# Mamba-2 block and octonion feed-forward on one core: a 32-byte fill ahead of the gate buffer

## The diff under test

One more buffer of 8 float32 values (32 bytes) in each partition is made just ahead of gbuf. Nothing reads or writes it. All buffers made after it begin 32 bytes later.

```diff
         oscale = sb("oscale", [P, 3])
         oth = sb("oth", [P, 2, 3])
         asum = sb("asum", [P, 3])
+        sb("line_fill", [P, 8])
         gbuf = sb("gbuf", [P, 2, SEQ])
```

## The program it belongs to

```python
x = hidden_states                                    # (2, 512, 512): 1024 tokens
h = x + mamba2(rmsnorm(x, ln1_w))                    # in-projection, conv, scan over chunks of 128, out-projection
mlp = silu(rmsnorm(h, ln2_w) @ gate_w.T) * (rmsnorm(h, ln2_w) @ up_w.T) @ down_w.T   # inner width 1792
x = layernorm(x + h + mlp)
g, u = oct_linear(x, w_gate), oct_linear(x, w_up)    # 8 octonion parts, 170 (padded to 176) wide each
x = layernorm(x + oct_linear(silu(g) * u, w_down))
```

## Where the time went without the edit

| what | value |
|---|---|
| median of 3 runs | 514.68 us (513.94 to 514.72) |
| profiled execution, its own time | 512.86 us |
| its span | 510.8 us, 6048 instructions |
| granted TensorE clock, mean | 0.997 |
| PE busy | 495.8 us (97%), 2229 matmuls |
| PEld (weight loads) busy | 392.4 us (77%) |
| DVE, ACT, POOL busy | 222.6, 156.7, 182.3 us |
| DMA | 31.63 MB, mean 62 GB/s |

### Its profile

The page is one execution under the profiler, slowest core; times in us unless marked ns, Lnnn a source line. Parts: engine busy times, 40 slices in busy tenths (PEclk is TensorE's granted clock), DMA queues, the critical chain, the costliest instruction groups (busy, mean ns, idle before and its releaser), DMA issues.

```text
span 510.8 us, 6048 instructions
## 1 busy us (share of the span) xinstructions
PE 495.8 (97%) x2229; PEld 392.4 (77%) x2229; DVE 222.6 (44%) x356; ACT 156.7 (31%) x251; POOL 182.3 (36%) x178
## 2 busy tenths in 40 slices
PE   6999999998999999999999999999999999999995
PEld 6978766665678888888888888888788888888884
DVE  4778995889851111111111163222776221122453
ACT  6558745242231121212112152223113423322000
POOL 5426698679441130302113031111323343333110
PEclk9999999999999999999999999999999999999998
DMA  8220252000005523214152324330000000000111
GB/s 308 109 83 6 78 171 82 1 0 1 1 0 151 155 73 87 89 55 141 25 145 63 92 74 134 86 88 5 1 1 0 1 0 1 0 1 1 63 41 62
DMA packets 32470, 31.63 MB, mean 62 GB/s; under 512 B 15552, under 2 KB 25792, under 8 KB 32448
## 3 DMA queue, kind: packets, MB, share of 16 engines
q1 hardware_dynamic: 32448, 31.34, 20.1%
HBM read 27.06 MB, written 4.26 MB: 61 GB/s over the span
## 4 chain that ended last, share of the span: by engine, by line
PE 82%; DVE 6%; issue 4%; POOL 4%; ACT 2%; DMA 1%; SPq 0%; POOLq 0%; DVEq 0%; ACTq 0%
PE ps L768 18%; PE ps L770 18%; PE ps L769 18%; PE ps L1042 8%; PE ps L1043 8%; PE ps L1074 3%; PE ps L1072 3%; DVE xn L1088 1%; POOL RH L420 1%; DVE yg L1242 1%; PE ps L776 1%; DMA xr<-x_rows 1%; POOL RL L422 1%; DVE AL L1315 1%; DVE S L1229 1%
## 5 line engine op out<-in xcount | busy, mean ns | idle before, releaser
L768 PE MATMUL ps<-AH,WH 128*128 128x512 f32 (+1 forms) x320 | 124.9, 390 | 0.9 <-DVE AL L296 0.9
L770 PE MATMUL ps<-AH,WL 128*128 128x512 f32 (+1 forms) x320 | 122.6, 383 | 0.0
L769 PE MATMUL ps<-AL,WH 128*128 128x512 f32 (+1 forms) x320 | 122.2, 382 | 0.0
L512 POOL TENSOR_TENSOR WL<-wraw,WH 128x1024 fp32r<-128x1024 f32 x18 | 43.2, 2400 | 156.7 <-ACT WH L687 122.3
L1287 DVE TENSOR_TENSOR hraw<-gbuf,ps 128x512 f32 (+1 forms) x28 | 19.2, 687 | 125.3 <-PE ps L770 125.3
L768 PEld LDWEIGHTS ps<-AH,WH 128*128 128x128 f32 x320 | 60.1, 188 | 14.7 <-issue 1.7
L770 PEld LDWEIGHTS ps<-AH,WL 128*128 128x128 f32 x320 | 60.1, 188 | 13.8
L1042 PE MATMUL ps<-AH,GU 128*128 128x512 f32 (+1 forms) x184 | 70.6, 388 | 0.0
L1043 PE MATMUL ps<-AL,GU 128*128 128x512 f32 (+1 forms) x184 | 70.2, 385 | 0.0
L769 PEld LDWEIGHTS ps<-AL,WH 128*128 128x128 f32 x320 | 60.1, 188 | 12.9 <-issue 0.2
L521 POOL TENSOR_TENSOR FL<-gbuf,FH 128x512 fp32r<-128x512 f32 x22 | 28.5, 1296 | 52.2 <-ACT FH L749 52.2
(11 more groups left out here) (148 smaller groups left out, 689.6 us busy)
## 6 DMA issues: line engine op xcount, KB each, us to landing
wraw<-w_stream SPq DMA_DIRECT2D x25, 512.0 KB, 3.7
GU<-gu_table SPq DMA_DIRECT2D x64, 88.0 KB, 3.4
out<-xr SPq DMA_DIRECT2D x8, 256.0 KB, 2.0
xr<-x_rows SPq DMA_DIRECT2D x3, 512.0 KB, 6.6
oraw<-oct_raw SPq DMA_DIRECT2D x1, 1056.0 KB, 9.9
wraw<-w_out SPq DMA_DIRECT2D x2, 512.0 KB, 3.4
DN<-dn_table SPq DMA_DIRECT2D x32, 32.0 KB, 2.0
gu_table<-tpos SPq DMA_DIRECT2D x2, 352.0 KB, 3.2
```

The lines of the kernel that those rows point to most:

```text
L512: pool.tensor_tensor(WL[:, slot, :], wraw[:, slot, :], f(WH[:, slot, :]), ALU.subtract).then_inc(w_lo, 1)
L768: pe.matmul(out_ap, sH, mH, start=start, stop=False)
L769: pe.matmul(out_ap, sH, mL, start=False, stop=False)
L770: return pe.matmul(out_ap, sL, mH, start=False, stop=stop)
```

## Timing with the edit

The kernel now needs 0.98% less time.

| | before | after |
|---|---|---|
| median | 514.31 us (4 runs, 513.49 to 514.72) | 508.84 us (4 runs, 507.84 to 509.82) |
| ratio | | 0.9902, 95% interval 0.9886 to 0.9919 |
| profiled execution, its own time | 512.86 us | 508.72 us |
| its span | 510.8 us | 506.9 us |

What follows compares the result with a forecast made beforehand. The prediction took TensorE to bound the kernel, with PE at 82% of the chain. Some 1,530 matmuls giving back 7 ns each, 10.7 us, would bring 514.7 us to 504 us, range 500.5 to 515.5.

Steps and rivals of the forecast that it cites:

- TensorE bounds it, and only the distance between two starts can matter: Whole kernel: PE holds 82% of the chain, AH/AL multiplies 70%, without waits inside stages; no instruction is added or removed.
- Not the offset costs, but two operands with different ones: Matmul stages: operands with different offsets past 64 bytes take 234 ns a step, octonion down with equal ones 227 ns.
- The change gives all of them the same [offset]: AH, AL and the weights behind gbuf: all get the same offset against 64 bytes, so matmuls give back 7 ns each.
- the forecast's own rule: Matmul stages: two operands with different offsets against multiples of 64 bytes cost time, 234 ns against 227 ns.
- 1,530 matmuls at 7 ns, 10.7 us: AH/AL matmuls: 70% of 510.8 us is 358 us, some 1,530 at 234 ns; 7 ns each gives 10.7 us.
- The rival: Octonion down: its 227 ns come from moving DN's eight short runs; time stays at 514.7 us; within 0.2%, chance 0.38.
- The way to the slower side: Octonion down alone changes, to 234 ns: its 31 us grow by 1 us, to 515.7; slower by over 0.2%, chance 0.10.

## Afterwards

### Why the prediction was right in kind and half off in size

The cause of the gain is the distance in the partition row between the stationary and the moving operand of each matmul: in the stages of the table below the matmuls started 226.7 to 227.2 ns apart where it is a multiple of 256 bytes, and 228.9 to 234.2 ns at the five other remainders modulo 256 that were run. The boundary of 64 bytes that the change aims at is not the cause. With all operands 32 bytes past that boundary, but as far from each other as after the change, the kernel took 508.03 us, as fast as the changed kernel's 508.84. With all weights on the boundary and AH and AL 32 bytes past it, so that the distance is that of the kernel before, it took 513.82 us, no faster than before. With a fill of 96 bytes, which makes the distance a multiple of 256 in every large stage, it took 504.38 us. Traffic of other engines is not the cause: the 314 matmuls of gate/up during which no VectorE, ScalarE or GpSimd instruction ran went from 233.4 ns apart before to 228.7 after the change and 226.7 with the fill of 96 bytes, and in octonion gate/up, which went from 233.3 to 228.9 and 227.2 ns, the DMA share was 0.00. The table has the start of the stationary operand minus that of the moving one, modulo 256, and behind the colon the mean distance between matmul starts. The remainders are no readings of a trace but differences of the addresses that the built program of each run gives its buffers. In the kernel before AH begins at byte 32,896 of the partition row, FH at 70,688, WH at 78,880, WOH at 140,576, GU at 160,800 and DN at 205,856. So WH lies 45,984 bytes behind AH, 179 times 256 and 160 more, and DN 135,168 behind FH, 528 times 256. A fill ahead of gbuf moves all of these but AH by its own size, a fill ahead of xr moves all of them, and the slices that the matmuls read step by multiples of 256 bytes. The small buffers take 928 bytes, 29 times 32, as the forecast assumed. xr, AH and AL lie 16,384 bytes apart, but begin 128 bytes past a multiple of it, which changes no difference.

| kernel | in-projection, gate/up | down | octonion gate/up | octonion down | time |
|---|---|---|---|---|---|
| before | 160: 233.3 ns | 96: 234.2 | 160: 233.3 | 0: 226.8 | 514.31 us |
| AH and AL moved, weights with them | 160: 233.3 | 96: 234.2 | 160: 233.3 | 0: 226.8 | 513.82 |
| fill of 32, the change | 192: 229.0 | 64: 233.3 | 192: 228.9 | 0: 226.7 | 508.84 |
| the same, and all of it 32 further | 192: 229.0 | 64: 233.3 | 192: 228.9 | 0: 226.7 | 508.03 |
| the change, with DN as one run | 192: 229.0 | 64: 233.3 | 192: 228.9 | 0: 226.7 | 507.36 (one run) |
| fill of 224 | 128: 233.1 | 128: 233.1 | 128: 233.2 | 0: 226.8 | 512.74 |
| fill of 96 | 0: 227.2 | 0: 226.9 | 0: 227.2 | 0: 226.7 | 504.38 |
| fill of 352 | 0: 227.2 | 0: 226.9 | 0: 227.2 | 0: 226.7 | 505.20 (one run) |

The kernel before was run again beside the others: it took 514.43 us beside the rows of 513.82, 508.03, 507.36 and 504.38 us, and 513.48 beside the fills of 224 and 352. In the column of the in-projection and gate/up the two are pooled; at remainder 0 gate/up alone took 226.8 ns and the in-projection 228.6 to 228.8.

- "TensorE bounds it, and only the distance between two starts can matter": right. The same instructions ran, at the same clock in the matmul stages, and 613 instead of 602 matmuls fitted into 140 us of gate/up. The forecast took the absence of waits inside the stages from the chain's shares, which cannot show it; the timeline of the kernel before does, where only three distances inside gate/up are above 245 ns (321, 314 and 318).
- "Not the offset costs, but two operands with different ones": right as to the first half: what counts is one operand against the other. But "different" has to be counted modulo 256, as the next step shows. The hint was already in the profile before: octonion down, both of whose operands are in the group that is moved together, ran at 227 ns while the others ran at 233 to 234.
- "The change gives all of them the same [offset]": this step failed. It counted the offset modulo 64. Counted modulo 256, as the runs want it, the operands still lie 64 bytes from a match after the change. That 32 bytes gained anything was luck by the forecast's own rule: a fill of 224 bytes also makes the operands agree modulo 64, and modulo 128 too, and the kernel took 512.74 us with 233 ns in these stages, against 513.48 before. The change happened to leave a remainder of 192, one that costs 229 ns. A fill of 96 bytes closes that gap; gate/up, down and octonion gate/up then run at 227 ns and the kernel takes 504.38 us, what was forecast for the change.
- "1,530 matmuls at 7 ns, 10.7 us": the count was near, the 7 ns were not: this is the term that was mis-sized, since 1,536 matmuls gained 3.6 ns on average. In-projection and gate/up gained 4.3 ns on 864 matmuls of 512 columns, 3.7 us; octonion gate/up 4.4 ns on 336, 1.5 us; down 0.9 ns on 336, 0.3 us. The sum is 5.5 us, and the medians differ by 5.5 us (514.31 to 508.84); so close an agreement is partly luck, as the runs of each kernel spread over 1.2 to 2.0 us, and the 0.8 us of the in-projection in that sum cannot be seen in the length of its stage: in the profiled execution after, the granted clock fell there, to a mean of 0.57 over 4 us. The out-projection, 96 matmuls more, went from 233.9 to 233.3 ns, under 0.1 us. Down gets so little because in it the operands have changed roles: there the activations are stationary and the weights move, so the same 64 bytes count with the other sign, 64 instead of 192, and cost 233.3 ns instead of 229.0.
- The rival, that the 227 ns of octonion down belong to its eight short runs, was wrong: with DN laid out as one run of 512 values the stage stays at 226.7 ns. The way to the slower side, that octonion down loses its speed when it moves, was wrong too: both its operands moved together, onto the boundary, and it stayed at 226.7 ns.

The weight loads do not show the effect: the load of 128 columns ahead of the matmuls that multiply AH with WH in the in-projection and gate/up is shown 188 ns long before (remainder 160), 189 after the change (192), 189 with the fill of 224 bytes (128) and 188 with the fill of 96 (0), while the distance between matmul starts there is 233.3, 229.0, 233.1 and 227.2 ns. No stage's mean distance came below 226.7 ns.

What stays open: the runs show that the distance between the operands sets the price, but not which part of the memory or of the engine makes it so. Only the remainders 0, 64, 96, 128, 160 and 192 were run. And the out-projection took 229.4 ns at remainder 0 (233.9 ns in the kernel before), 2 ns above the others. The trace of the fill of 96 bytes tells where these 2 ns sit: there the first twelve distances after any break in the stream average 230.2 ns in the in-projection, 230.0 in gate/up, 229.1 in down and 229.5 in octonion gate/up, and from the thirteenth on 226.7 in all four. The out-projection runs in groups of twelve matmuls between transposes and scan work, so it has nothing but such first ones. Why a stream begins slower was not tried.

### What to carry to other kernels

In a kernel bound by TensorE, compare the distance between matmul starts stage by stage before anything else: a stage that is some nanoseconds faster at the same shape and clock (here 226.8 ns against 233.3) can show what the others could have. Then look at where the stationary and the moving operand begin relative to each other, modulo 256 bytes, and bring that to zero with a fill between the buffers; for fp32r matmuls of 512 columns it was worth 2% here, for 96 bytes in each partition. A fill that only reaches a round address can gain half of it (32 bytes, 1.0%) or nothing clear of noise (224 bytes, 0.1%), and the distance can shift with any small buffer that is added later.

### What the runs showed of the hardware that was not expected

- A matmul of 128x512 in fp32r behind its own weight load took 227 ns in the large stages where the operands' distance was a multiple of 256 bytes, and 229 to 234 ns elsewhere, with the same instructions at the same clock (1.00 in the stretches of 140 and 70 us). Moving both operands together by 32 bytes had no effect (508.03 against 508.84 us), and octonion down, whose operands keep their distance, stayed at 226.7 to 226.8 ns wherever the fills put them.
- The effect has a direction: 192 bytes from moving to stationary cost 229 ns, 64 bytes cost 233 ns. The two were measured in different stages, gate/up and down, but these agree within 0.3 ns where their remainders are the same (0 and 128).
- After a break the stream begins slower: at remainder 0, 229 to 230 ns over the first twelve distances and 226.7 ns from there on (the fill of 96 bytes).
- From 34.8 to 37.8 us of the profiled execution after, where the granted clock was 0.50, seven distances of the in-projection were 426 to 427 ns, 1.86 times the 229 ns at a granted clock of 1.00 and not twice.
- The shape of the moving read had no effect: eight runs of 64 values, 2,816 bytes apart, and one run of 512 took the same 226.7 ns.
